# Carrying the key's score bias inside the key matrix, in an attention and expert kernel

## What was changed

The mean of a normalised row is zero, so that a row plus one sums to 256. The change copies the transposed normalised rows with a bias of one and carries the keys' bias, divided by 256, in every row of the key matrix (`mt` is evicted with `key_fold` as bias, `g_col` with `c_col`). What the ones pick up of the keys themselves is taken off `bq` at setup, by the row sums of Wq. The diagonal tile, the ones-matmuls and the extra column of V are gone, and `mt` is evicted after the last setup products.

```diff
-        wv_ext = sb("wv_ext", [P, KD, D + 1])
+        wvt = sb("wvt", [P, KD, D])
-        ident_c = sb("ident_c", [P, P])
+        key_fold = sb("key_fold", [P, KD])
-        s_diag = [piece(SK, SK) for i in range(2)]
...
 # TensorE, each step
                     for j in range(TJ):
                         for k in range(KD):
-                            nc.tensor.matmul(b_s[:, j, :], xnt[:, k, j * P:(j + 1) * P], kt[:, k, :],
-                                             start=(k == 0), stop=False)
-                        ins = nc.tensor.matmul(b_s[:, j, :], ones[0:SK, :], s_diag[pa], start=False, stop=True)
+                            ins = nc.tensor.matmul(b_s[:, j, :], xnt[:, k, j * P:(j + 1) * P], kt[:, k, :],
+                                                   start=(k == 0), stop=(k == KD - 1))
...
-                    for cols in (slice(0, D), slice(D, D + 1)):
-                        for k in range(KD):
-                            ins = nc.tensor.matmul(b_v[:, cols], ctxt[:, k, :], wv_ext[:, k, cols],
-                                                   start=(k == 0), stop=(k == KD - 1))
+                    for k in range(KD):
+                        ins = nc.tensor.matmul(b_v, ctxt[:, k, :], wvt[:, k, :], start=(k == 0), stop=(k == KD - 1))
...
 # ScalarE, setup
             act.wait_ge(setup_mm, 2)
             for c in range(KD):
-                nc.scalar.copy(mt[:, c, :], bank[c][:, 0:D])
-                ins = nc.scalar.copy(wv_ext[:, c, 0:D], bank[2 + c][:, 0:D])
+                ins = nc.scalar.copy(wvt[:, c, :], bank[2 + c][:, 0:D])
...
             act.wait_ge(setup_mm, 5)
-            nc.scalar.copy(wv_ext[:, :, D], bank[5][:, 0:2])
-            nc.scalar.copy(g_col[:, :], bank[5][:, 2:4])
+            nc.scalar.copy(key_fold[:, :], bank[5][:, 0:2])
             nc.scalar.copy(c_col[:, :], bank[5][:, 4:5]).then_inc(setup_ev, 1)
             act.wait_ge(setup_ev, 3)
-            nc.scalar.activation(ident_c[:, :], ident[:, :], ACT.Identity, scale=c_col[:, 0:1]).then_inc(setup_ev, 2)
+            for c in range(KD):
+                nc.scalar.activation(mt[:, c, :], bank[c][:, 0:D], ACT.Identity, bias=key_fold[:, c:c + 1])
+            nc.scalar.activation(g_col[:, :], bank[5][:, 2:4], ACT.Identity, bias=c_col[:, 0:1]).then_inc(setup_ev, 2)
...
 # ScalarE, each step
-                    nc.scalar.copy(xnt[:, :, :], b_x).then_inc(xnt_ready, 1)
+                    nc.scalar.activation(xnt[:, :, :], b_x, ACT.Identity, bias=ones[:, 0:1]).then_inc(xnt_ready, 1)
...
 # VectorE, setup
+            dve.wait_ge(proj_w_loaded, 48)
+            chain(nc.vector.tensor_reduce(key_fold[:, :], wqkv[:, 0, :, :], AX.X, ALU.add))
             dve.wait_ge(small_loaded, 16 * N_SMALL)
+            chain(nc.vector.tensor_tensor(bqk[:, 0, :], bqk[:, 0, :], key_fold[:, :], ALU.subtract))
+            chain(nc.vector.tensor_scalar(bqk[:, 0, :], bqk[:, 0, :], 1.0 / D, None, ALU.mult))
             nc.vector.tensor_copy(bq_rep, bqk[:, 0, :].unsqueeze(2).to_broadcast([P, KD, P])).then_inc(bq_spread, 1)
...
 # VectorE, each step
-                    if isinstance(b, int) and b == 0:
-                        dve.wait_ge(setup_ev, 5)
-                    nc.vector.tensor_tensor(v_sb[p], b_v[:, 0:D], bv_bc[0:SK, :], ALU.add)
-                    nc.vector.scalar_tensor_tensor(out=s_diag[p], in0=ident[0:SK, 0:SK], scalar=b_v[:, D:D + 1],
-                                                   in1=ident_c[0:SK, 0:SK], op0=ALU.mult, op1=ALU.add).then_inc(v_ready, 1)
+                    nc.vector.tensor_tensor(v_sb[p], b_v, bv_bc[0:SK, :], ALU.add).then_inc(v_ready, 1)
```

More of the change, by code:

```diff
@@ L173, in build @@
         seat_token = mt[:, :, :].rearrange("p k d -> p (k d)")[:, 0:UNITS].bitcast(I32)
-        seat_target = wv_ext[:, :, :].rearrange("p k d -> p (k d)")[:, 0:UNITS].bitcast(I32)
+        seat_target = wvt[:, :, :].rearrange("p k d -> p (k d)")[:, 0:UNITS].bitcast(I32)
         gap = sb("gap", [P, TJ])
@@ L227, in build @@
         b_kt = bank[1][:, 256:256 + KD * SK].rearrange("p (k s) -> p k s", k=KD)
-        b_v = bank[2][0:SK, 0:D + 1]
+        b_v = bank[2][0:SK, 0:D]
         b_s = bank[3][:, 0:TJ * SK].rearrange("p (j s) -> p j s", j=TJ)
```

## What the kernel has to compute

```python
# x: (16, 256, 256), ctx: (16, 120, 256)
q = layernorm(x)
qp = q @ Wq.T + bq;  kp = ctx @ Wk.T + bk;  vp = ctx @ Wv.T + bv
x = x + softmax(qp @ kp.T / 16) @ vp
h = layernorm(x)                        # 4096 tokens of 256
logits = h @ Wr.T + br                  # 8 experts, the best 2 of a token are taken
w = softmax(top 2 of logits)
out = sum over the 2 experts e of w[e] * (gelu(h @ W1[e].T + b1[e]) @ W2[e].T + b2[e])
y = layernorm(h + out) * ln_w + ln_b    # h here is the normalised x
```

## Where the time went without the edit

| | before |
|---|---|
| time, median of 3 (lowest to highest) | 671.07 us (666.03 to 672.51) |
| the profiled execution's own time | 672.68 us |
| its span | 671.0 us |
| mean granted TensorE clock | 0.926 |
| TensorE matmul busy | 575.4 us, 86% |
| TensorE weight load busy | 511.9 us, 76% |
| VectorE busy | 451.5 us, 67% |
| ScalarE busy | 285.7 us, 43% |
| GpSimd busy | 322.8 us, 48% |

### Profiler output for the unedited kernel

One profiled execution on the slowest core, in us unless ns is written; L12 is line 12 of the kernel. 1 busy time (PEld: TensorE's weight loads), 2 busy tenths in 40 slices (PEclk: granted clock), 3 DMA queues, 4 the chain that ended last, 5 costly groups with the idle time before them and its releaser, 6 DMA issues.

```text
span 671.0 us, 18378 instructions
## 1 busy us (share of the span) xinstructions
PE 575.4 (86%) x5001; PEld 511.9 (76%) x5002; DVE 451.5 (67%) x1373; ACT 285.7 (43%) x700; POOL 322.8 (48%) x501
## 2 busy tenths in 40 slices
PE   6999989999737999999999999999999999995000
PEld 5899889888625898989989898989898998674000
DVE  1589998889873675757575766667575756553585
ACT  2687767666324424243333333342424333331342
POOL 3024432434314265665555464556465554633596
PEclk9999999889657999999999999999999999999555
DMA  6356665455423032323323232323232322321843
GB/s 213 104 178 195 183 205 150 154 180 186 131 65 127 18 58 44 60 40 56 41 54 47 48 47 48 47 48 55 41 61 41 55 35 41 49 33 19 239 142 125
DMA packets 56916, 61.49 MB, mean 92 GB/s; under 512 B 9480, under 2 KB 52432, under 8 KB 56752
## 3 DMA queue, kind: packets, MB, share of 16 engines
q1 hardware_dynamic: 38896, 37.94, 18.4%
q0 software_dynamic: 13632, 18.91, 18.0%
q10 hardware_dynamic: 4352, 4.20, 1.8%
HBM read 39.00 MB, written 22.02 MB: 91 GB/s over the span
## 4 chain that ended last, share of the span: by engine, by line
PE 70%; DVE 12%; POOL 6%; issue 5%; DMA 2%; ACT 2%; DVEq 1%; SPq 0%; POOLq 0%; ACTq 0%
PE bank L820 10%; PE bank L822 9%; PE bank L821 9%; PE bank L842 9%; PE bank L843 9%; PE bank L844 9%; PE bank L685 2%; PE bank L799 2%; POOL w1hi L624 2%; PE bank L730 2%; DVE st L1074 2%; PE bank L776 1%; PE bank L705 1%; DMA sums_dram<-xn,mt 1%; POOL w1lo L617 1%
## 5 line engine op out<-in xcount | busy, mean ns | idle before, releaser
L980 ACT ACTIVATE stage<-bank,mt 128x256 f32<-128x256 f32 (+1 forms) x312 | 125.0, 452 | 179.2 <-PE bank L822 148.4
L580 POOL DMA_INDIRECT sums_dram<-xn,mt x71 | 114.3, 1609 | 132.6 <-DVE xn L1240 117.0
L820 PE MATMUL bank<-xnt,w1hi 128*128 128x256 f16 (+1 forms) x624 | 164.4, 265 | 7.4 <-DVE xnt L1213 3.7
L821 PE MATMUL bank<-xnt,w1hi 128*128 128x256 f16 (+1 forms) x624 | 163.8, 264 | 0.0
L822 PE MATMUL bank<-xnt,w1lo 128*128 128x256 f16 (+1 forms) x624 | 163.7, 264 | 0.0
L842 PE MATMUL bank<-w2hi,stage 128*128 x568 | 154.9, 273 | 2.4 <-DVE xn L1240 2.2
L843 PE MATMUL bank<-w2lo,stage 128*128 x568 | 154.8, 273 | 0.0
L844 PE MATMUL bank<-w2hi,stage 128*128 x568 | 154.8, 273 | 0.0
L1222 DVE CAST stage<-stage 128x512 f16<-128x512 f32 (+1 forms) x156 | 74.5, 478 | 114.3 <-PE bank L844 113.5
L1224 DVE TENSOR_TENSOR stage<-stage 128x512 f16<-128x512 f32 (+1 forms) x156 | 102.3, 655 | 5.4
L564 POOL DMA_INDIRECT xg<-tokens_dram,mt x71 | 74.4, 1047 | 50.1 <-PE bank L799 30.8
(11 more groups left out here) (184 smaller groups left out, 956.5 us busy)
## 6 DMA issues: line engine op xcount, KB each, us to landing
stage<-in_L_ffn_W_dram SPq DMA_DIRECT2D x16, 768.0 KB, 5.1
x<-in_x_dram SPq DMA_DIRECT2D x16, 256.0 KB, 4.7
tokens_dram<-xn SPq DMA_DIRECT2D x16, 256.0 KB, 2.2
sums_dram<-xn SPq DMA_DIRECT2D x16, 256.0 KB, 2.8
stage<-in_L_ffn_W_dram SPq DMA_DIRECT2D x16, 256.0 KB, 3.8
w1hi<-sums_dram SPq DMA_DIRECT2D x16, 256.0 KB, 4.3
out_dram<-w1hi ACTq DMA_DIRECT2D x16, 256.0 KB, 2.4
ctx_sb<-in_ctx_dram SPq DMA_DIRECT2D x16, 120.0 KB, 4.1
```

What stands on the lines that cost most here:

```text
L580: nc.gpsimd.indirect_dma_start(out=sums_dram, out_offset=bass.IndirectOffsetOnAxis(ap=sidx[p][:, t:t + 1], axis=0), in_=y_sb[p][:, t, :], ...
L820: nc.tensor.matmul(dst, w1hi[:, col], xhi[:, k, 0:bt], start=(k == 0), stop=False)
L821: nc.tensor.matmul(dst, w1hi[:, col], xlo[:, k, 0:bt], start=False, stop=False)
L980: ins = nc.scalar.activation(h32[:, c * bt:(c + 1) * bt], f_h[q][:, (c % 2) * bt:(c % 2 + 1) * bt], ACT.Gelu, bias=b1s[p][:, c:c + 1], sca ...
```

## Measured

Run time went down by 0.87%.

| | before | after |
|---|---|---|
| time, median (lowest to highest), 16 runs each | 670.75 us (666.03 to 673.53) | 664.60 us (661.62 to 667.15) |
| ratio, with its 95% interval | | 0.9913 (0.9893 to 0.9932) |
| profiled execution: span | 671.0 us | 665.1 us |
| TensorE, VectorE, ScalarE busy | 575.4, 451.5, 285.7 us | 563.7, 447.3, 284.6 us |
| mean granted TensorE clock | 0.926 | 0.927 |

A forecast was written before the change was run, and what follows sets the result against it. No single engine was taken to bound the attention steps. They were to save 7 us, with 0.5 us lost in the setup and 0.5 us in the biased copy: 6 us less, 665 us, 8 times in 10 between 659 and 671 us.

The forecast's parts named there:

- Three early steps at 0.66 us: First attention steps, following TensorE: removed ones-matmuls and one-column products of V save 0.66 us each, 2.0 us together.
- Five VectorE steps at 0.3 us: Attention steps whose chain of waits is nearly all VectorE: its removed operation saves 0.3 us each, 1.5 us together.
- Eight mixed steps at 0.45 us: Later attention steps, chain changing between VectorE, TensorE, GpSimd and ScalarE: 0.45 us saved each, 3.6 us together.
- The setup, 0.5 us more: Ahead of the first step: two biased key-matrix copies after the last setup product, about 0.5 us longer.
- The biased copy, 0.5 us more: ScalarE's 512-column copy of the transposed rows: its bias adds perhaps 0.1 us a step, counted as 0.5 us.
- The experts as they were: Expert stage behind the attention steps: claimed to stay as it is, no change in time.

## Review

### Why the prediction was right in its sum and partly wrong in its steps

The forecast was 665 us and the median 664.6 us. The main cause is that TensorE and VectorE both lost work in attention steps that both of them nearly fill: in a step of 8.90 us before, the one was busy for 8.69 and the other for 8.67 us. Four kernels that all have the changed setup show it. In them TensorE's removed matmuls, VectorE's removed operation, both or none were put back without use; the numbers are ratios to the kernel before:

| | VectorE's operation put back | VectorE's operation gone |
|---|---|---|
| TensorE's matmuls put back | 1.0015 (0.9991 to 1.0040) | 0.9967 (0.9944 to 0.9990) |
| TensorE's matmuls gone | 1.0000 (0.9974 to 1.0027) and 0.9981 (0.9957 to 1.0006) | 0.9913 (0.9893 to 0.9932) |

Taking away VectorE's operation brought 0.5% with TensorE's matmuls in place, and 0.7 to 0.9% with them gone; the intervals lie apart in both cases, the first only just. Taking away the matmuls brought 0.5% with VectorE's operation gone, again just apart, but 0.15 to 0.3% with it in place, where the intervals overlap. So the whole gain needs both parts. Whether they bring more together than their sum isn't shown by the times: 0.6 to 0.8% for the sum and 1.0% for both lie within the noise of four kernels.

The 16 attention steps are counted below from the first, which starts at 16.12 us before and at 17.06 us after.

- **"Three early steps at 0.66 us" on TensorE, 2.0 us.** The engine was right: with the matmuls put back alone, steps 2 and 3 took 7.35 us again, against 7.13 and 6.53 us. The sum was about right, 1.83 us in the two traces (0.80, 0.21 and 0.82 us), the price of a step wasn't. The one-column products take 0.34 and not 0.2 us, so that the work is worth 0.8 us: they had been priced by the difference of two groups of matmuls, which end differently. Step 3 gained that. The first gained it at the lower clock, since TensorE ran at half its pace in both traces of it. Step 2 gained 0.21 us, as TensorE then stood idle for 0.82 us of it, for 0.32 before. And with the matmuls gone alone, step 4 was 0.42 us longer than before.
- **"Five VectorE steps at 0.3 us", 1.5 us.** This term failed in its size. Steps 4 to 7 gained 0.33 us together. Taking away VectorE's operation alone brought 0.71 us there: 0.26 us in each of steps 4 and 5, but 0.1 us in each of steps 6 and 7. With the matmuls gone as well step 4 is 0.42 us longer again, 8.27 for 7.85 us. The chain of waits before showed VectorE as last, and the forecast took for granted that nothing stood close behind it. But in steps 6 and 7 the eviction of transposed weights on ScalarE waited for an exponential, and that for GpSimd's normalisation; with VectorE 0.26 us shorter, it waited 0.27 us for that eviction. With GpSimd's short subtraction moved ahead of the normalisation the two steps fell from 8.83 and 8.81 to 8.45 and 8.44 us and the kernel from 0.9913 to 0.9860 of the time before. The two intervals overlap a little (0.9893 to 0.9932 and 0.9807 to 0.9912), but the step lengths leave no doubt of the chain.
- **"Eight mixed steps at 0.45 us", 3.6 us.** The two traces give 4.3 us, but one of their three falls of the clock before has no counterpart after, and a second trace of the kernel before has two like the kernel after and takes 78.86 us for these steps: against it the gain is 2.8 us. So part of the 4.3 us is the luck of two executions. The reason came out in half. Undisturbed, steps 10 and 11 take 19.1 us before and 18.7 us after, and such a pair takes 18.7 us as well with the matmuls put back: that is VectorE's operation, some 0.2 us a step. The rest comes where TensorE's clock fell to 1.2 GHz for a while, of which the forecast has nothing: such a pair took 20.6 us before and 19.2 to 19.5 us after. The page "TensorE: Matmul & The Clock Gate" of the Trainium skill (section "Terms") puts the penalty of slow time at its length times the missing share of the clock. For 3.4 us that is 1.7 us, an estimate from that page; the traces show less, 1.4 to 1.5 us with the matmuls in place (before, and with them put back alone), and 0.5 and 0.8 us after. Shorter work on TensorE that it can catch up with is the likely reason, but with VectorE's operation alone put back the same subtraction gives 0.7, 1.2 and 1.4 us, so that it isn't shown to be the only one.
- **The setup, 0.5 us more.** Right: the wait ahead of the first step grew by 0.46 us.
- **The biased copy, 0.5 us more.** Right for the instruction, wrong for its price to the kernel: it takes 0.70 in place of 0.59 us, and with all work put back the steps were as long as before to 0.02 us. It cost nothing there; in the kernel after, where ScalarE has 3% of the chain that ended last for 2% before, it wasn't tried by itself. The page "ScalarE: Activation LUTs" of the Trainium skill (section "What ACT_TABLE_LOAD costs") states about 93 ns for each pointer operand of an activation, and 280 ns and 0.833 ns an element for one with such a bias, which makes 0.71 us for 512 elements, an estimate from that page. The trace's 0.70 us agrees, and the 0.117 us more are near the 93 ns.
- **The experts as they were.** Right: 470.1 us in both, within the 2 us by which this stretch differs between the traces.

So the sum of 665 us was met in part by luck: the five VectorE steps brought 1.2 us less than forecast, the copy cost 0.5 us less, and the late steps gained partly by the clock.

What stays open: how many stretches at 1.2 GHz fall among the attention steps. The last eight steps had three and two in two traces of the kernel before, three with all work put back, two after, and one with the matmuls alone put back. With VectorE's operation alone put back they had three in one trace, and in the other two of which one was twice as long. Each fall came within 2.5 us behind a wait of TensorE for VectorE of 0.9 to 1.3 us, but about half of these waits brought none. With VectorE's operation in place and the matmuls gone there are five such waits of 1.3 us among these steps, for three of 1.2 us before. That would explain why this kernel's gain is lost, but it is argued and not shown. One or two traces each is thin, so the split of the 4.3 us is that of single executions and not of the medians. Moving GpSimd's subtraction in the kernel before, without the change, wasn't tried either.

### What to carry to other kernels

A chain of waits that names one engine says nothing of how close the next one stands. Before pricing a removed instruction, look how long the second and third chains of the same step are; here VectorE's took 8.9 us, the one through GpSimd and ScalarE 8.8 us, and TensorE was busy for 8.7 us. Moving one instruction of 0.2 us on GpSimd, the least busy engine of these steps, brought another 0.5%, where taking 16 us of work off the two others had brought 0.9%. When work is put back to price it, hold each kernel against the one with all of it put back, so that the setup of the change is in both. And where single executions of one kernel differ in the places of the slow clock, compare steps of the same state, and read the sum from many runs.

### What the runs showed of the hardware

TensorE fell to 1.2 GHz for 3.4 us at a time among nearly dense work: it was busy 7.16 us of the 8 us before such a stretch, with one wait of 1.24 us, which ended 1.6 us before the clock fell. Another execution of the same kernel had the same wait of 1.24 us and no fall behind it. Undisturbed steps of that kernel, from the second to the ninth, repeat to 0.02 us between the two. One stretch of 3.4 us made its pair of steps 0.5 to 1.5 us longer than an undisturbed pair of the same kernel. At the start of a launch the clock row can read 1.00 while TensorE runs at half its pace: four 128x128 transposes took 1.09 us there, and 0.63 us in an execution that had come to full clock by then. On GpSimd the power of a 128x4 tile took 1.12 us and a subtraction of a 128x2 tile 0.20 us.
